# Block sums of a masked softmax rescaled in place in two PSUM bank pairs, six blocks in place of five

### What is the reference?

```python
h = jnp.maximum(_layernorm(x, axis=-1), 0.0)          # x: 8192 x 64
Wh, We = h @ W, entity_embs @ W                       # W: 64 x 64
scores = (Wh @ a1)[:, None] + (We @ a2)[None, :]
e = jnp.where(scores > 0, scores, 0.2 * scores)
e = jnp.where(adj > 0, e, -9e15)                      # adj: 8192 x 8192 int32
attention = softmax(e, axis=1)
out = x + elu(attention @ entity_embs + h)
```

### What was edited?

The sums of a block are no longer copied, turned and merged behind it. Each parity of blocks has one pair of PSUM banks, features and denominators, and from the third block on the matmuls add onto what the bank holds. Ahead of that, TensorE spreads the difference of the two shifts (`spread_apart`), ScalarE takes Exp of it (`make_ratio_rows`), and VectorE multiplies the pair in place (`rescale`). In the last block the older pair is rescaled into SBUF; at the end it is added to the newer pair, and that sum is turned once. The six blocks have 8, 10, 12, 14, 10 and 10 tiles, and the step lists and the division of codes and masks among the engines are new.

```diff
-BLOCKS = [8, 10, 14, 16, 16]
+BLOCKS = [8, 10, 12, 14, 10, 10]
...
-FIND_AT = [0, 5, 5, 5, 7]
-LEVELS_AT = [0, 5, 5, 6, 7]
-CHAIN_AT = [0, 3, 3, 2, 3]
+FIND_AT = [0, 4, 5, 5, 9, 8]
+LEVELS_AT = [0, 4, 5, 5, 9, 7]
+CHAIN_AT = [0, 2, 2, 2, 4, 4]
 CHAIN_END_AT = [max(at - 1, 0) for at in CHAIN_AT]
-COMPARE_AT = [max(at - 2, 1) for at in CHAIN_AT]
-SPREAD_AT = [0, 4, 4, 4, 4]
-ROWS_AT = [0, 2, 2, 2, 2]
-COPY_AT = [1, 3, 1, 1, 0]
-COPY_DENS_AT = [1, 2, 1, 10, 0]
-TURN_AT = [0, 7, 2, 10, 0]
-MERGE_AT = [3, 11, 14, 14, 0]
-SCALE_AT = [0, 9, 13, 15, 15]
-RATIO_AT = [0, 6, 1, 13, 3]
-CHAIN_AFTER, ROWS_AFTER = 10, 8
+SPREAD_AT = [0, 4, 5, 4, 5, 5]
+ROWS_AT = [0, 2, 2, 2, 3, 3]
+APART_AT = [0, 17, 4, 3, 4, 4]
+RATIO_ROWS_AT = [0, 31, 1, 1, 1, 1]
+RESCALE_AT = [0, 6, 0, 0, 0, 0]
+JOIN_APART_AT = 0
+JOIN_ROWS_AT = 5
+JOIN_AT = 9
+CHAIN_AFTER = 6
+ROWS_AFTER = 7
 CHAIN = 3
+SHIFTS = 3
...
-CODE_STEP = [-1, -1, -1, -1, -1, -1, -1, -1, -1, -1, -1, 1, 1, 1, 1, 1, 1, 2, 4, 5, 5, 7, 7, 7, 10, 10, 12, 12,
-             12, 12, 12, 12, 16, 16, 16, 16, 16, 18, 21, 21, 21, 22, 23, 24, 24, 25, 25, 25, 29, 31, 31, 31, 31,
-             31, 34, 35, 36, 36, 37, 37, 38, 38, 39, 39]
-CODES_BY = ("AAAAAAAA" "AAADADDAAA" "DDAADAAADDDDAA" "DDDAAAADADDDADAA" "ADDDAAADADDADADA")
-MASKS_ON = ("DPPDDPPP" "DPPPPPPDPP" "PPPPPPPPPPPPPP" "DPPPDPPPPPPPPPPP" "DPPPPPPDPPPPPPPP")
+CODE_STEP = [-1, -1, -1, -1, -1, -1, -1, -1, 2, 3, 3, 3, 3, 3, 3, 3, 3, 3, 5, 7, 7, 7, 12, 12, 12, 12, 12, 12, 12,
+             12, 15, 17, 17, 17, 17, 21, 22, 22, 22, 22, 23, 24, 24, 24, 29, 29, 29, 29, 29, 29, 30, 33, 34, 34, 40,
+             42, 42, 42, 42, 43, 43, 44, 44, 44]
+CODES_BY = ("AAAAAAAA" "ADDDAAADDA" "ADADDDDADAAA" "ADDAAAAADDDDAA" "DDDDAAAADA" "DDADAADDDA")
+MASKS_ON = ("DDDPPPPD" "DPPDPPPDPP" "DPPPPPPPPDPP" "DPPPPPPPPPPPPD" "PPPPPPPPPP" "DDPPPPPDPP")
 CODE_ON_ACT = [by == "A" for by in CODES_BY]
 MASK_ON_POOL = [on == "P" for on in MASKS_ON]
...
         shift_neg = sb("shift_neg", [P, NT])
-        shift = sb("shift", [P, 2, NT], BF16)
-        shift_diff = sb("shift_diff", [P, NT])
-        ratio = sb("ratio", [P, 2, NT])
+        shift = sb("shift", [P, SHIFTS, NT], BF16)
+        ratio_rows = sb("ratio_rows", [P, BANK])
         bare = sb("bare", [P, NT])
...
+        old_sb = sb("old_sb", [P, 2 * BANK])
         acc_sb = sb("acc_sb", [P, BANK])
...
-        acc = [ps("acc0", [P, BANK]), ps("acc1", [P, BANK])]
+        pair = [ps("pair0", [P, 2 * BANK]), ps("pair1", [P, 2 * BANK])]
+        acc = [both[:, 0:BANK] for both in pair]
+        dens = [both[:, BANK:2 * BANK] for both in pair]
         spread = ps("spread", [P, N])
-        dens = [ps("dens0", [P, BANK]), ps("dens1", [P, BANK])]
...
-                if b > 0 and s == min(FIRST[b] + SCALE_AT[b], FIRST[b + 1] - 1):
-                    pool.wait_ge(merged, b)
-                    pool.wait_ge(ratio_ready, b)
-                    pool.tensor_tensor(sums[:, :, :], sums[:, :, :], wide(ratio[:, b % 2, :]), ALU.mult
-                                       ).then_inc(scaled, 1)
                 if s == NJ - 4:
...
             nc.scalar.activation(ident_bf[:, :], ident[:, :], ACT.Copy, scale=SHIFT_DOWN_PE).then_inc(ident_bf_ready, 1)
+            nc.scalar.activation(ident_neg[:, :], ident[:, :], ACT.Copy, scale=-SHIFT_DOWN_PE
+                                 ).then_inc(ident_bf_ready, 1)
...
-            def make_ratio(b):
-                act.wait_ge(diff_ready, b)
+            def make_ratio_rows(b):
+                act.wait_ge(shifts_apart, b - 1)
                 if b > 2:
-                    act.wait_ge(scaled, b - 2)
-                    act.wait_ge(merged, b - 1)
-                nc.scalar.activation(ratio[:, b % 2, :], shift_diff[:, :], ACT.Exp).then_inc(ratio_ready, 1)
+                    act.wait_ge(rescaled, b - 2)
+                nc.scalar.activation(ratio_rows[:, :], apart_ps, ACT.Exp, scale=1.0 / SHIFT_DOWN_PE
+                                     ).then_inc(ratio_rows_ready, 1)
...
-            def copy_features(b):
-                act.wait_ge(features_summed, b + 1)
-                if b > 0:
-                    act.wait_ge(sums_turned, b)
-                nc.scalar.activation(acc_sb[:, :], acc[b % 2][:, :], ACT.Copy).then_inc(acc_copied, 1)
...
                     copy_shifts(k)
-                if s in RATIO_STEP[1:]:
-                    make_ratio(RATIO_STEP.index(s))
+                for k in ahead_of(s, RATIO_ROWS_AT):
+                    if k > 1:
+                        make_ratio_rows(k)
+                if joins_at(s, JOIN_ROWS_AT):
+                    make_ratio_rows(NB)
                 for c in codes_at(s):
                     if CODE_ON_ACT[c]:
                         make_code(c)
-                for k in behind(s, COPY_AT):
-                    copy_features(k)
-            copy_features(NB - 1)
...
-                    if b > 1:
-                        dve.wait_ge(shift_spread, b - 1)
-                    dve.tensor_tensor(shift[:, b % 2, :], shift_pos[:, :], shift_neg[:, :], ALU.min
+                    if b > 2:
+                        dve.wait_ge(shift_spread, b - 2)
+                        dve.wait_ge(shifts_apart, b - 2)
+                    dve.tensor_tensor(shift[:, b % SHIFTS, :], shift_pos[:, :], shift_neg[:, :], ALU.min
                                       ).then_inc(shift_ready, 1)
-            def compare_shifts(b):
-                dve.wait_ge(shift_ready, b + 1)
-                if b > 1:
-                    dve.wait_ge(ratio_ready, b - 1)
-                dve.tensor_tensor(shift_diff[:, :], shift[:, b % 2, :], shift[:, (b - 1) % 2, :], ALU.subtract
-                                  ).then_inc(diff_ready, 1)
+            def rescale(b):
+                dve.wait_ge(ratio_rows_ready, b - 1)
+                dve.wait_ge(features_summed, b - 1)
+                dve.wait_ge(used, FIRST[b - 1] // 2)
+                both = pair[b % 2][:, :].rearrange("p (k n) -> p k n", k=2)
+                kept = both if b < NB else old_sb[:, :].rearrange("p (k n) -> p k n", k=2)
+                dve.tensor_tensor(kept, both, ratio_rows[:, :].rearrange("p (o n) -> p o n", o=1).to_broadcast(
+                    [P, 2, BANK]), ALU.mult).then_inc(rescaled, 1)
             def mask(s):
...
-            def copy_dens(b):
-                dve.wait_ge(used, FIRST[b + 1] // 2)
-                if b > 0:
-                    dve.wait_ge(dens_turned, b)
-                dve.tensor_copy(dens_sb[:, :], dens[b % 2][:, :]).then_inc(dens_copied, 1)
+            def join_dens():
+                dve.wait_ge(used, NJ // 2)
+                dve.tensor_tensor(dens_sb[:, :], dens[(NB - 1) % 2], old_sb[:, BANK:2 * BANK], ALU.add
+                                  ).then_inc(dens_joined, 1)
+            def join_features():
+                dve.wait_ge(features_summed, NB)
+                dve.tensor_tensor(acc_sb[:, :], acc[(NB - 1) % 2], old_sb[:, 0:BANK], ALU.add
+                                  ).then_inc(features_joined, 1)
             def turned_dens(b):
                 return turned_dens_ps[b % 2][:, :, 0:DENS_ROWS:P // 4].rearrange("p q (h k) -> p h q k", h=HALVES)
             def turned_sums(b):
-                return acc[b % 2][:, :].rearrange("p (q h f) -> p h q f", h=HALVES, f=F)
-            sums_by_half = sums[:, :, :].rearrange("p (h q) f -> p h q f", h=HALVES)
-            def scale_den(b):
-                dve.wait_ge(ratio_ready, b)
-                dve.wait_ge(merged, b)
-                return done(dve.tensor_tensor(den[:, :], den[:, :], ratio[:, b % 2, :], ALU.mult))
-            def merge(b):
-                dve.wait_ge(dens_turned, b + 1)
-                done(dve.tensor_reduce(by_half(den_part[:, :] if b > 0 else den[:, :]), turned_dens(b),
-                                                AX.X, ALU.add))
-                if b > 0:
-                    n_den = scale_den(b)
-                    dve.wait_ge(scaled, b)
-                dve.wait_ge(sums_turned, b + 1)
-                if b > 0:
-                    after(n_den)
-                    done(dve.tensor_tensor(den[:, :], den[:, :], den_part[:, :], ALU.add))
-                    dve.tensor_tensor(sums_by_half, sums_by_half, turned_sums(b), ALU.add).then_inc(merged, 1)
-                else:
-                    dve.tensor_copy(sums_by_half, turned_sums(b)).then_inc(merged, 1)
...
                 for c in codes_at(s):
                     if not CODE_ON_ACT[c]:
                         make_code(c)
-                for k in ahead_of(s, COMPARE_AT):
-                    compare_shifts(k)
+                for k in ahead_of(s, RESCALE_AT):
+                    if k > 1:
+                        rescale(k)
                 if ends and s + 1 < NJ:
                     mask(s + 1)
-                for k in behind(s, COPY_DENS_AT):
-                    copy_dens(k)
-                for k in behind(s, MERGE_AT):
-                    merge(k)
+                if joins_at(s, JOIN_AT):
```

(105 more changed lines are left out.)

1 line of the change is left out of this document (removed).

### What did one profiled run look like?

The page is one execution under the profiler, slowest core; times in us unless marked ns, Lnnn a source line. Parts: engine busy times, 40 slices in busy tenths (PEclk is TensorE's granted clock), DMA queues, the critical chain, the costliest instruction groups (busy, mean ns, idle before and its releaser), DMA issues.

```text
span 166.1 us, 3939 instructions; the slowest of 8 cores (162.1 to 166.1 us)
## 1 busy us (share of the span) xinstructions
PE 134.6 (81%) x1250; PEld 50.4 (30%) x1250; DVE 138.3 (83%) x201; ACT 122.5 (74%) x131; POOL 91.6 (55%) x80
## 2 busy tenths in 40 slices
PE   0598393789968999666999979999989969999850
PEld 0436230452212332221433423343322313333220
DVE  0799598167969899789999997999899999996564
ACT  3140774486699996969999799999998779886411
POOL 3009900060530890626998950978686797998200
PEclk9999959755999999999999999999999999999998
DMA  3998999999999999999999999996000000000001
GB/s 96 263 237 275 391 311 327 345 314 336 349 330 347 324 319 283 311 330 313 344 345 322 318 331 356 325 315 220 22 6 0 0 4 0 0 6 0 0 0 63
DMA packets 10323, 36.43 MB, mean 219 GB/s; under 512 B 1216, under 2 KB 1472, under 8 KB 10304
## 3 DMA queue, kind: packets, MB, share of 16 engines
q1 hardware_dynamic: 10224, 36.18, 67.6%
q10 hardware_dynamic: 80, 0.02, 0.2%
HBM read 35.93 MB, written 0.26 MB: 218 GB/s over the span
## 4 chain that ended last, share of the span: by engine, by line
DMA 38%; PE 18%; DVE 15%; issue 14%; POOL 4%; ACT 4%; SPq 4%; DVEq 1%; POOLq 0%; ACTq 0%
DMA adj_slots<-adj 38%; DVE weights L601 11%; PE acc L814 9%; PE dens L827 5%; POOL codes L326 4%; PE spread L772 2%; SPq L280 2%; ACT weights L394 2%; SPq L276 1%; ACT codes L361 1%; DVE codes L588 1%; DVE codes L543 1%; DVE bare L682 1%; POOL bare_part L339 1%; ACT low L427 0%
## 5 line engine op out<-in xcount | busy, mean ns | idle before, releaser
L326 POOL TENSOR_TENSOR codes<-codes,shift_rows 128x512 int32<-128x512 int32 x55 | 75.6, 1398 | 46.0 <-ACT shift_rows L381 29.8
L601 DVE SCALAR_TENSOR_TENSOR weights<-u_rows,v_cols,codes 128x1024 f32<-128x1024 f32 x64 | 79.6, 1275 | 2.2 <-POOL codes L326 1.3
L394 ACT ACTIVATE weights<-weights,bias_cols 128x1024 f32<-128x1024 f32 x64 | 71.9, 1142 | 10.2 <-DVE weights L601 9.7
L814 PE MATMUL acc<-weights,ent_sb 128*32 128x512 f32 x512 | 66.5, 600 | 6.8 <-ACT weights L394 6.6
L361 ACT ACTIVATE codes<-adj_slots 128x1024 bf16<-128x1024 int32 x38 | 39.4, 1049 | 15.8 <-DMA adj_slots<-adj 15.7
L827 PE MATMUL dens<-weights,ones 128*32 128x512 f32 x256 | 33.8, 593 | 0.7 <-ACT weights L394 0.7
L814 PEld LDWEIGHTS acc<-weights,ent_sb 128*32 128x32 f32 x512 | 15.1, 109 | 38.9 <-issue 37.5
L772 PE MATMUL spread<-codes,ladder 128*32 128x512 bf16 x256 | 19.7, 391 | 5.0 <-ACT codes L361 4.9
L543 DVE TENSOR_SCALAR codes<-adj_slots 128x1024 bf16<-128x1024 int32 x26 | 18.8, 743 | 2.9 <-DMA adj_slots<-adj 2.9
L827 PEld LDWEIGHTS dens<-weights,ones 128*32 128x32 f32 x256 | 8.8, 110 | 17.5 <-issue 17.5
L772 PEld LDWEIGHTS spread<-codes,ladder 128*32 128x32 bf16 x256 | 8.2, 97 | 19.0 <-issue 16.9
(11 more groups left out here) (102 smaller groups left out, 82.4 us busy)
## 6 DMA issues: line engine op xcount, KB each, us to landing
adj_slots<-adj SPq DMA_DIRECT2D x64, 512.0 KB, 13.7
ent_sb<-ent SPq DMA_DIRECT2D x4, 512.0 KB, 8.5
xs<-x SPq DMA_DIRECT2D x1, 256.0 KB, 3.5
out<-result SPq DMA_DIRECT2D x2, 128.0 KB, 1.8
params_sb<-params ACTq DMA_DIRECT2D x1, 16.5 KB, 3.9
```

Source lines behind the costliest of these rows:

```text
L326: pool.tensor_tensor(slot, slot, shift_rows[:, b % 2, :].bitcast(I32), ALU.add).then_inc(masked_pool, 1)
L394: nc.scalar.activation(w, w, ACT.Exp, bias=bias_cols[:, s:s + 1]).then_inc(weights_ready, 1)
L601: dve.scalar_tensor_tensor(out=weights[:, s % W_SLOTS, :], in0=u_rows[:, :], scalar=v_cols[:, s:s + 1], in1=codes[:, s % CODE_SLOTS, :], o ...
L814: last = pe.matmul(acc[b % 2][h * F + k:h * F + k + STRIP, :], ent[:, s, k:k + STRIP], weights[:, s % W_SLOTS, h * BANK:(h + 1) * BANK], s ...
```

### How fast was the old version?

| | before |
|---|---|
| median of 3 runs | 166.6 us |
| the profiled execution | 167.87 us |
| its span, slowest core | 166.1 us (cores 162.1 to 166.1) |
| VectorE busy | 138.3 us (83%) |
| TensorE busy (matmuls) | 134.6 us (81%) |
| ScalarE busy | 122.5 us (74%) |
| GpSimd busy | 91.6 us (55%) |
| granted TensorE clock, mean of the slowest core | 0.954 |
| chain of waits: adjacency transfers | 38% |

### What did the forecast say?

VectorE was taken to bound the kernel from about 77 us on: 166.6 - 3.1 - 1.2 - 0.6 + 3.3 = 165.0 us, brought to 164.5 by earlier VectorE idle time; range 161.3 to 168.5.

### What happened to the run time?

The kernel now needs 1.3% more time.

The changed kernel takes 169.44 us (median of six runs, 168.06 to 171.42) against 166.87 us for the kernel before it (165.58 to 167.47): ratio 1.0132, 95% interval 1.0080 to 1.0185. It is slower by 1.3%, where 1.3% faster was forecast. Medians and ranges hold all runs; ratios leave out the few slow runs in which one half of the chip's cores ran at a lower clock.

A forecast was written before the change was run, and what follows sets the result against it.

The forecast's parts named there:

- VectorE sets the pace from about 77 us on: From about 77 us VectorE is the limit, 9.96 us busy in 80:90; backlog start and its VectorE work set the end.
- The third block ends two tiles earlier, so the backlog starts 3.1 us sooner: Third block's search needs tiles up to 29, not 31, at 1.58 us each, so it can end about 3.1 us sooner.
- The wait for GpSimd and the other idle time go, 1.2 us: GpSimd loses four rescales and 4 of 55 masks; most of VectorE's 1.27 us wait at 150.73 us goes, 1.2 us.
- Net VectorE work +3.3 us: After 77 us: rescales 6.0, chain 0.7, masks 2.4, codes 1.2 added; copies and adds 4.8, small merge operations 2.2 removed.
- Part of it falls into idle time ahead of 77 us, which brings it to 164.5: Part of VectorE's +3.3 us falls into its idle time before 77 us, lowering the sum from 165.0 to 164.5 us.
- TensorE's extra work is taken by its slack: TensorE trades four pairs of turns for five difference spreads, about +1.5 us, which its slack takes.
- The tail wins 0.6 us: In the tail two adds of new sums onto old go, against a feature copy becoming an add: 0.6 us gained.
- The strongest way to the other side: late codes, a stalled stream, 169: Tiles 8 to 10 coded at steps 2 and 3 stall transfers some 3 us, shifting later blocks: 169; slower over 1%, 0.22.

### Why was the prediction wrong?

The kernel became slower by 1.3% (169.4 us against 166.9) where 164.5 us were forecast. **The main cause lies in two places of the new step lists: tiles 8 to 17 are coded too late, and TensorE is sent to wait for a shift too early.** With tiles 8 to 17 coded early again and TensorE's shift spread of blocks 1 to 3 moved to three steps ahead of the block, and the in-place sums, the six blocks and the division of work left as changed, the kernel took 167.65 us against 167.88 for the kernel before on the same chip: ratio 0.999 (0.995 to 1.003). The kernel before was 0.5 to 0.9% slower in that set than in the others; but the changed kernel with one feature matmul of four left out, which leaves TensorE as busy as it was (66.4 us of 70 in both), took 169.73 us in the same set, so undoing the two gains 1.2% there. Either of the two undone alone left most of the loss: 1.010 (1.004 to 1.016) with the codes early, 1.012 (1.006 to 1.019) with the spread later.

The times of the single cores show of what kind the loss is. Mean of all cores, and how far the slowest is above that mean, averaged over the runs that the ratios use, each beside the kernel before in its own set (us):

| kernel | mean core | slowest above it | kernel before in its set |
|---|---|---|---|
| changed | 164.6 | 2.7 | kept for one execution only: 164.0, 2.1 |
| changed, codes early | 164.9 | 2.1 | 163.5, 2.0 |
| changed, spread later | 164.6 | 2.8 | 163.5, 1.3 |
| changed, both | 164.7 | 1.4 | 164.7, 1.3 |
| changed, one feature matmul of four left out | 165.1 | 3.1 | 164.7, 1.3 |
| before, codes late | 165.9 | 2.4 | 163.5, 2.0 |

In the one set that holds both, undoing the two brings the slowest core from 3.1 to 1.4 us above the mean and the mean itself down by 0.4 us: most of the gain is on the slowest core. It is not all of the story: with the codes early, the whole loss against its own kernel before is in the mean core (1.4 us) and none to speak of in the distance (0.1).

Where the cores part, the profiled executions show. With the codes late, the transfers stall near 40 us, since tile 18 can't be issued until tile 8 is coded at step 2: the longest wait of the DMA queue grows from 6.1 to 13.7 us, and between 40 and 44 us the cores get 16 to 270 GB/s in place of 330 to 374. The three cores that get least are the three slowest at the end. On the slowest, step 8 starts at 57.0 us against 54.1 in the mean. After that nobody catches up: VectorE, which has hardly any idle time, takes nearly the same time from step 18 to 63 on every core (77.9 to 79.7 us). With only the spread later, step 8 starts between 51.1 and 57.7 us over the cores and step 63 between 149.8 and 156.5; with both undone, between 53.4 and 55.5, and between 152.0 and 154.2. These are single executions. For the early spread the trace shows TensorE standing 2.56 us for a shift, with the clock down to 0.83 of full speed in the mean of 70 to 80 us. Why each of the two is enough to keep most of the loss is not shown; the comparison across sets of runs leaves some tenths of a per cent open too.

Point by point:

- *VectorE sets the pace from about 77 us on.* Right, and shown: with 14 of 46 steps adding nothing to the feature sums, TensorE was busy 58.5 us in place of 66.4 between 80 and 150 us, VectorE's 69.6 us stayed and step 18 to step 63 took 79.1 us in both. It does not set the loss by itself: with both places of the lists undone this stretch still took 78.9 us.
- *The third block ends two tiles earlier, so the backlog starts 3.1 us sooner.* This step failed by half. Step 18 starts 1.6 us sooner (74.3 against 75.9 us, means of the cores). The step assumed a stream that runs on as before; it stalls first. The stall is at most a part of what is missing: without it step 18 started at 73.4 us with the codes early, and at 74.1 with the spread later as well.
- *The wait for GpSimd and the other idle time go, 1.2 us.* Held: idle time from step 18 to 63 fell from 2.8 to 1.4 us.
- *Net VectorE work +3.3 us.* Mis-sized. In that stretch it grew from 73.3 to 77.7 us (length less idle), +4.4. The sums' own part was as costed: 4.5 us of rescales for 5.4 us of copies and merges. Masks and codes were not: the forecast put 3.6 us on four more masks and two more codes. The lists in fact move five masks to VectorE (from 9 to 14), and in this stretch alone two more masks and two more codes cost 2.3 and 2.1 us, 4.4 together, since a mask now takes 0.81 us in the mean in place of 0.65: some begin while GpSimd's is running. Three shift chains took 2.9 us where two took 1.4, so the extra chain came to 1.5, not 0.7 us. Also, copies and a merge that lay ahead of step 18 were counted as saved behind it.
- *Part of it falls into idle time ahead of 77 us, which brings it to 164.5.* No such gain is seen: step 18 starts 1.6 us sooner in all, and everything behind it counts in full.
- *TensorE's extra work is taken by its slack.* True of the pace, but its order was not looked at. In the timelines TensorE starts its matmuls in the order of the lists, and these make it stop at step 13 for a shift that VectorE makes after step 17. All waits of this kind were 2.9 us before and 7.2 us after on the slowest core; this is one of the two places whose undoing, together, removed the loss.
- *The tail wins 0.6 us.* Held, within a tenth: from step 63 to the end of the span 11.4 in place of 11.9 us.
- *The strongest way to the other side: late codes, a stalled stream, 169.* A time near it came. Its mechanism was half right: the late codes put into the kernel before cost 1.8% (170.1 against 167.1 us) there, by a step 18 that starts 2.9 us late. In the changed kernel the stall did not shift every block of every core by 3 us: step 18 came 1.6 us sooner in the mean, and the stall held some cores back much more than others. Undoing the late codes alone brought 1.013 to 1.010, which is within the intervals.

The sum was one of a typical core. In the profiled executions that core lost 0.8 us (mean span 164.8 against 164.0): 1.6 us won up to step 18 and 0.5 in the tail, 3.0 lost between. The measured loss is 2.2 us (0.0132 x 166.9); the slowest core's distance from the mean, 2.7 us against 1.3 to 2.0 before, is of the size of the rest. No term of the forecast stood for it.

What the in-place sums are worth by themselves: put alone into the kernel before, with its five blocks, they took 168.05 against 167.06 us, ratio 1.005 (1.002 to 1.008). VectorE's work from step 18 to 63 fell by 1.9 us there, but its idle time grew from 2.8 to 6.0 us, in waits for the shift rows, the ratio rows and GpSimd. Leaving the ratio out gave 1.0025 (0.998 to 1.007), which doesn't settle how much of it is the chain from shift to rescale; better places for its steps were not tried.

### What carries over to other kernels?

When every core runs alone and the slowest one is the time, a schedule has two prices: what a mean core pays, and how far it lets one core fall behind. Compare both over all cores before you trust a sum made for one. A work item that frees a landing slot is part of the transfer stream, so moving it back by a few steps is paid in transfer time (here 58 in place of 330 GB/s for 4 us on the slowest core). And an instruction that stands in an engine's list four steps ahead of the one that feeds it makes the engine stand (here 2.56 us). Two such flaws can hide each other: undoing one of them alone brought next to nothing here.

### What did the runs show of the hardware?

- Matmuls of 32 columns whose outputs lie in different groups of 32 PSUM partitions start about 7 ns apart: leaving out one of four left a step at 1.06 us of busy time (1.07 with all four). Leaving out all four in 14 steps freed 7.9 us of TensorE's 66.4 between 80 and 150 us. The Trainium skill, TensorE: Matmul & The Clock Gate, section "Part 3: Packing small matmuls — row/col tiling", says that such tiles run concurrently a few ns apart; the trace agrees, with 7 ns.
- A code (bf16 from int32) or a mask (int16) on VectorE takes 0.69 us alone and up to 1.78 us when it begins while GpSimd works on a mask. Where GpSimd's began after it, it kept 0.69 us. The exponent, which reads PSUM, kept its 1.27 to 1.29 us throughout. On the slowest core the codes and masks together took 6.8 us more than their medians would, (847-686) x 28 + (844-683) x 14 ns, against 1.5 us before.
- TensorE's granted clock fell from 2.4 to 1.2 GHz in part of the stretch from 70 to 80 us, in which it was busy 7.44 of 10 us: it stood from 71 to 73.7 us, and the granted clock was 0.55 of full speed from 73 to 74 us and 0.50 until 76. In the kernel with the pause filled (9.24 us busy) it stayed at 2.4 GHz. In the kernel before, the slowest core was busy 6.72 of these 10 us and kept 2.4 GHz throughout.
